# Layer B's later weight loads: issued by SyncE behind exponentials instead of by ScalarE

**Trace summary.** The page is one execution under the profiler, slowest core; times in us unless marked ns, Lnnn a source line. Parts: engine busy times, 40 slices in busy tenths (PEclk is TensorE's granted clock), DMA queues, the critical chain, the costliest instruction groups (busy, mean ns, idle before and its releaser), DMA issues.

```text
span 163.4 us, 3221 instructions; the slowest of 8 cores (158.7 to 163.4 us)
## 1 busy us (share of the span) xinstructions
PE 137.4 (84%) x1206; PEld 90.3 (55%) x1210; DVE 83.2 (51%) x182; ACT 63.7 (39%) x134; POOL 57.5 (35%) x127
## 2 busy tenths in 40 slices
PE   6794935999199999967995979799999999999681
PEld 2232303576155667646764756699975556764360
DVE  2123033699979889762355779203355860133151
ACT  3224015854312565844725320634130255840410
POOL 2208309789125117994005703612005431001400
PEclk9998696999759999999999999789999999999998
DMA  3899989436762599991000000003763000000001
GB/s 130 140 342 324 152 167 349 115 83 175 190 169 67 175 265 207 292 330 48 4 0 0 4 0 0 0 0 104 202 181 95 8 2 8 4 0 4 0 0 64
DMA packets 10709, 17.97 MB, mean 110 GB/s; under 512 B 1843, under 2 KB 7475, under 8 KB 10292
## 3 DMA queue, kind: packets, MB, share of 16 engines
q1 hardware_dynamic: 8816, 12.40, 28.4%
q10 hardware_dynamic: 1878, 5.37, 11.4%
HBM read 11.92 MB, written 0.26 MB: 75 GB/s over the span
## 4 chain that ended last, share of the span: by engine, by line
PE 49%; DMA 15%; DVE 13%; ACT 6%; issue 6%; POOL 4%; SPq 3%; ACTq 1%; DVEq 0%; POOLq 0%
DMA w_qkv<-wqkv 11%; PE ps_pool L670 8%; PE ps_pool L707 8%; PE ps_pool L738 5%; PE ps_pool L652 5%; PE ps_pv L791 5%; DMA qt_a<-nmt 4%; PE ps_pool L765 4%; PE ps_pool L742 4%; PE ps_pool L661 4%; PE ps_pool L768 2%; ACT xn L872 2%; DVE ln_stats L1066 1%; DVE base_high L1147 1%; SPq L624 1%
## 5 line engine op out<-in xcount | busy, mean ns | idle before, releaser
L1122 DVE TENSOR_REDUCE pm<-ps_pool 128x2 f32<-128x512 f32 (+1 forms) x36 | 23.7, 687 | 6.0 <-PE ps_pool L742 5.7
L971 ACT ACTIVATE pt<-ps_pool 128x512 f32<-128x512 f32 x36 | 20.4, 598 | 10.9 <-PE ps_pool L768 9.4
L1000 POOL TENSOR_SCALAR ln_rstd<-ln_means 128x1 f32<-128x1 f32 x7 | 3.0, 422 | 42.5 <-DVE ln_means L1068 42.5
L661 PE MATMUL ps_pool<-w_qkv,xt 128*128 128x512 f32 x32 | 17.2, 689 | 0.7 <-ACT xt L875 0.7
L738 PE MATMUL ps_pool<-kt_a,qt_a 102*128 102x128 bf16 (+1 forms) x64 | 10.6, 280 | 3.8 <-issue 3.8
L707 PE MATMUL ps_pool<-xt,w_qkv 128*128 128x128 f32 x96 | 12.9, 299 | 0.8 <-ACT xt L875 0.8
L1031 POOL CAST nms<-pm 128x8 bf16<-128x8 f32 (+1 forms) x16 | 3.0, 188 | 29.6 <-DVE pm L1122 29.3
L707 PEld LDWEIGHTS ps_pool<-xt,w_qkv 128*128 128x128 f32 x96 | 12.5, 213 | 1.1 <-issue 1.0
L742 PE MATMUL ps_pool<-masks 128*128 128x256 bf16 (+1 forms) x36 | 12.6, 351 | 0.0
L791 PE MATMUL ps_pv<-pt,v 128*17 128x128 f32 (+1 forms) x384 | 11.9, 248 | 0.3 <-ACT ot_b L875 0.3
L661 PEld LDWEIGHTS ps_pool<-w_qkv,xt 128*128 128x128 f32 x32 | 6.9, 227 | 8.4 <-issue 6.9
(11 more groups left out here) (125 smaller groups left out, 286.0 us busy)
## 6 DMA issues: line engine op xcount, KB each, us to landing
w_qkv<-wqkv ACTq DMA_DIRECT2D x6, 512.0 KB, 7.2
w_qkv<-wqkv SPq DMA_DIRECT2D x2, 1024.0 KB, 14.1
kt_a<-pieces_t SPq DMA_DIRECT2D x12, 128.0 KB, 2.4
qt_a<-pieces_t SPq DMA_DIRECT2D x12, 128.0 KB, 2.4
kt_b<-pieces_t SPq DMA_DIRECT2D x12, 128.0 KB, 2.4
w_qkv<-wqkv SPq DMA_DIRECT2D x4, 256.0 KB, 6.2
w_out<-wout SPq DMA_DIRECT2D x1, 1024.0 KB, 17.6
w_base<-wbase ACTq DMA_DIRECT2D x2, 512.0 KB, 4.4
```

Of the source, the lines that this page charges most:

```text
L661: ins = pe.matmul(bank(*unit), a[:, c, :], w[:, c, :], start=c == 0, stop=c == KC - 1)
L971: nc.scalar.activation(pt[:, k % PT_RING, :], bank("st", l, t, n), ACT.Exp, scale=HD ** -0.5).then_inc(S["exp"], 1)
L1122: nc.vector.tensor_reduce(pm[:, unit_no[(l, t)], columns * n:columns * (n + 1)], bank("s", l, t, n).rearrange("p (j k) -> p j k", j=column ...
```

**Timings so far.**

| what | value |
|---|---|
| measured time, median of 3 | 175.24 us (175.2 to 177.85) |
| profiled execution, span of its slowest core | 163.4 us (cores 158.7 to 163.4) |
| TensorE busy | 137.4 us (84%) |
| VectorE busy | 83.2 us (51%) |
| ScalarE busy | 63.7 us (39%) |
| GpSimd busy | 57.5 us (35%) |
| SyncE's longest wait, for the first pieces of layer B | 61.9 us |
| queue q1 / q10 | 12.40 MB / 5.37 MB |
| chain that ended last: PE, DMA, DVE, ACT | 49%, 15%, 13%, 6% |

**Task.**

```python
x = hidden_states                                  # (4, 256, 512)
x = x + attn_a(layernorm(x), Wqkv, ..., Wout)      # 32 heads of 16, q/k layer norm, ALiBi, causal over 256
x = x + ffn(layernorm(x), W_base, b_base, W_gate, A, B)
x = x + attn_b(layernorm(x), Wq, bq, ..., Wo, bo)  # causal softmax attention with its own weights
x = x + ffn(layernorm(x), W_base, b_base, W_gate, A, B)

def ffn(x, W_base, b_base, W_gate, A, B):          # 8 experts of rank 16, the top 2 weighted
    h = einsum("bnd,erd->bner", x, A) * route_w[..., None]
    return x @ W_base.T + b_base + einsum("bner,eor->bno", h, B)
```

**Modification.** The function `load` moves from ScalarE's block to SyncE's. There it gets a wait for exponential n to be done; the wait for `vv` that the `w_base` loads had stays. Order, sizes, destinations and semaphores are the same. The plan itself, which still counts the loads as ScalarE's, isn't touched; SyncE takes its loads in plan order, between the spreads of layer A and those of layer B. `peak_rows` stays on ScalarE.

```diff
         @block.sync
+            def load(n):
+                name, i = LATER_PARTS[n]
+                half = slice(KC // 2 * i, KC // 2 * (i + 1))
+                sp.wait_ge(*done("exp", *banks[n]))
+                if name == "wb":
+                    for t in (EARLY, LATE):
+                        sp.wait_ge(*done("vv", A, t))
+                    sp.dma_start(w_base[:, half], wbase[:, half]).then_inc(F["wb_in"], 16)
+                elif name == "wo":
+                    sp.dma_start(w_out[:, B, half], wout[B, :, half]).then_inc(wo_in[B], 16)
...
-            does = {"spread": spread}
+            does = {"spread": spread, "load": load}
...
         @block.scalar
-            def load(n):
-                name, i = LATER_PARTS[n]
-                half = slice(KC // 2 * i, KC // 2 * (i + 1))
-                if name == "wb":
-                    for t in (EARLY, LATE):
-                        act.wait_ge(*done("vv", A, t))
-                    act.dma_start(w_base[:, half], wbase[:, half]).then_inc(F["wb_in"], 16)
...
```

More of the change, by code:

```diff
@@ L619, in spread @@
                             .then_inc(spread_in[(l, t, u)], 16)
+            def load(n):
[8 more added lines that the diff above has]
+                    sp.dma_start(w_out[:, B, half], wout[B, :, half]).then_inc(wo_in[B], 16)
+                elif name == "rows":
+                    sp.dma_start(kt[B][PEAK[B]:ROWS[B]].bitcast(U16), c_rows_k[PEAK[A] - ALIBI:]).then_inc(F["rows_in_b"], 16)
+                else:
+                    sp.dma_start(w_qkv[:, B, name, half], wqkv[B, name, :, half]).then_inc(w_in[(B, name)], 16)
             sp.dma_start(x[:, EARLY, :], x_in[0:P, :]).then_inc(x_in_sem[EARLY], 16)
@@ L988, in _ @@
             does = {"ln1_norm": ln1_norm, "ln2_norm": ln2_norm, "qk_norm": qk_norm, "xt_copy": xt_copy, "w_high": w_high, "xt_high": xt_high, "at_copy": at_copy,
-                    "x2t_copy": x2t_copy, "x2t_high": x2t_high, "hwt_copy": hwt_copy, "piece_high": piece_high, "piece_mid": piece_mid, "load": load, "peak_rows": peak_rows,
+                    "x2t_copy": x2t_copy, "x2t_high": x2t_high, "hwt_copy": hwt_copy, "piece_high": piece_high, "piece_mid": piece_mid, "peak_rows": peak_rows,
                     "peak_copy": peak_copy, "exp": exp, "o_copy": o_copy, "route_exp": route_exp}
```

**After the run.** The edit cost 1.7% of the run time.

The kernel after takes 177.91 us (median of 4, 177.84 to 178.8) against 175.95 us for the kernel before (four executions, 175.2 to 177.85): a ratio of 1.0173, with an interval of 1.0098 to 1.0247. It is slower, by 1.0 to 2.5%; 172.5 us was forecast. The spans of the two profiles (163.4 and 177.0 us) are not a comparison: in the profile of before every core had a mean granted clock of 0.94 to 0.96, in that of after of 0.79 to 0.81. That the kernel before, too, takes some 175 us where its slowest cores are at about 0.80 is shown further down.

A forecast was written before the change was run, and what follows sets the result against it. TensorE was taken to set the pace in attention A (53 to 75 us), one dependent chain following later. Savings of 2.55 + 0.27 = 2.8 us, about 2.7 kept, gave 172.5 us, range 170.9 to 175.2.

The forecast's parts named there:

- The small transfer is late because it stands behind the loads in ScalarE's queue.: Attention A: row-maxima transfer, issued at 67.29 us, over 7 us behind 512 KB loads; without them it lands within 4 us.
- the way to the other side: Strongest rival: full DMA engines keep the transfer late; loads up to 1 us later hold VectorE's splitting; about 176 us.
- The loads are issued at about the same place as before.: Layer B's weight loads: each exponential ends within about 1 us of ScalarE's issue, so weights arrive much as before.
- A gap of 2.55 us is there to be closed.: TensorE's one large gap in attention A, ended at 74.68 us by the row-maxima transfer; closing it saves 2.55 us.
- ScalarE, rid of the issues, saves 0.27 us on the chain.: The load issue at 53.98 us holds ScalarE's copy at 54.41 us, on the chain; removing it saves 0.27 us.

**Why the prediction was wrong.**

The main cause: the change moved the last load of layer B (512 KB) from 1.7 us behind to 0.3 us ahead of a small transfer of a few KB, the row maxima of a group of heads, that TensorE waits for. The DMA engines are full then, and the small transfer landed later: on cores at a granted clock of about 0.80, which set the time, TensorE went on 7.5 us after its issue (22 cores) instead of 6.5 (the 5 of 6 cores that had to wait). TensorE's wait grew from 0.74 to 1.9 us, and in 15 of 22 such cores the clock then fell to 0.50 for some 3 us, against none of 6 before. The stretch from the issue to VectorE's first residual sum of layer A grew from 17.7 to 19.7 us and the mean span from 170.4 to 172.5 us. As an estimate from these figures, about 3.4 us at 0.50 instead of 0.81 lose 1.3 us, in 15 of 22 cores 0.9 us on average; and the wait is 1.2 us longer: together these come to the 2.1 us. With only that load put back behind the small transfer, SyncE still issuing, the kernel took 174.92 us, where the kernel before took 174.8 and the kernel after 177.43 on the same chip. With only that load moved ahead in ScalarE's own queue and nothing else changed, the kernel before took 178.15 us.

- *The small transfer is late because it stands behind the loads in ScalarE's queue.* This is the step that failed first. In a queue without the loads it took 7.23 us, with the loads ahead of it in one queue 7.25 us. At equal clock (about 0.80) and with the last load ahead of it in both, TensorE went on 7.5 us after its issue with SyncE issuing the loads (22 cores) and 7.6 us with ScalarE issuing them (6). With five of the loads held back until the small transfers were through, TensorE didn't wait at all. It was the load on the DMA engines, which the prediction had named as the way to the other side. The Trainium skill, "DMA: Bandwidth & Descriptors", section "Issuing engines are not separate DMA queues", says that transfers begun by different engines run on the same 16 DMA engines and interleave; by that, a second queue takes no transfer out of the loads' way, and the 7.23 us agree. The Trainium skill, on the same page, section "Queues, rings and completion order", says that a transfer's semaphore is raised only after every earlier write of that DMA engine, across its queues; that would also make a load issued just ahead delay the small one, and no run here tells it from waiting among the packets.
- *The loads are issued at about the same place as before.* The prediction had every exponential end within about a microsecond of its load's issue by ScalarE. This failed for the one load where it mattered: load 10 stood behind exponential 13 in ScalarE's order, not right behind exponential 10, and the small transfer lay in between. On a core at 0.81 exponential 10 had ended 2.0 us before ScalarE issued that load (62.50 against 64.52 us). SyncE's wait for exponential 10 alone released it 2.0 us earlier against the small transfer.
- *A gap of 2.55 us is there to be closed.* The gap was read from an execution at a clock of 0.94 to 0.96, in which the slowest core's span was 163.4 us, while the times were 175.2 us and more. A time is 1.8 us longer than the slowest core's span (178.8 against 177.0 us in the profiled execution of after), so a gap of 11.8 us was the sign that the timed executions were others. At 0.80, TensorE comes to the transfer later and waited 0.74 us: there was a third of the gain to be had, even by the mechanism that was forecast.
- *ScalarE, rid of the issues, saves 0.27 us on the chain.* This can be seen at full clock only. The time from the issue of the small transfer ahead of that copy to the issue of the one behind it was there a median of 2.43 us with ScalarE issuing the loads (10 cores of the kernel before) and 2.14 us with SyncE issuing them (10 cores), 0.29 us less; at 0.80 it was 2.54 and 2.50 us. With the last load put back behind, SyncE's kernel has a mean span of 159.8 us at full clock against 160.7 us before, at waits of 2.4 and 2.6 us; where the rest of these 0.9 us comes from isn't shown (the last load also stood 1.5 to 4.0 us behind the small transfer in these cores, 1.45 us in the kernel before). At 0.80 the same kernel has 170.7 against 170.4 us. With the load ahead the spans at full clock are 160.7 us before and after, as if the saving and a longer wait cancelled; with only two such cores of the kernel after profiled, that stays open.
- *The way to the other side: about 176 us, because VectorE's splitting of v's weights is held up.* Its first half, full DMA engines, was the truth; its second wasn't: in the profile after, VectorE starts that splitting at 70.28 us without a wait. The loss came through the earlier load and the clock instead, and that the 176 us lie near the measured 177.91 is luck.

**What to carry to other kernels.**

A small transfer that an engine waits for isn't helped by a queue of its own while loads fill the DMA engines: hold back the loads that aren't needed soon (here five of them, 3 us under the kernel after and 1 us under the kernel before on cores at about 0.80), or see to it that they are issued behind it. When issues move to another engine, compare the new place of each with the latency-bound transfers around it, since the old engine's order may have been what kept them apart. Before a gap is read as gain, hold the profile's span and clock against the measured time: a profile from another clock has other gaps.

**What the runs showed of the hardware that was not expected.**

- Cores of one chip, even of one die, had granted clocks of 0.95 and 0.80 in one execution: cores 0 and 1 at 0.956 and 0.947, cores 2 and 3 at 0.807 and 0.813, with spans of 159.0 and 162.2 against 169.3 and 167.6 us. On one chip the kernel before took 175.0 and 174.8 us on two occasions (17 executions each), and on another, where no core's mean was under 0.91, 166.09 us.
- A wait of 1.8 us was followed by half the clock. In the profile after, the clock fell to 0.50 at 78.0 us, when TensorE had been back at work for 1.4 us, and came back at 81.4 us. Of the 22 cores of the kernel after at about 0.80, the 15 with such a lapse had waits of 1.6 to 2.6 us and a stretch of 20.2 us from the small transfer's issue to the first residual sum, the 7 without it waits of 1.3 to 1.9 us and 18.5 us. With the five loads held back there was no wait and no lapse in 8 cores.
